# A zeros tile of its own, fewer zero products, the last pair's down products in two free banks, and new orders of the steps

## The diff under test

- `zeros`, a tile of 128 x 256, is filled first, and the zero products read it and not `kz`. The four groups of zero products have 14, 6, 3 and 3 members instead of 18, 10, 5 and 5, and the third stands ahead of the first transposes of x. The third and fourth groups no longer name a wait of their own.
- The down products of the last of the 12 pairs (`down` 22 and 23) leave `acc`. The new step `down_last` sums them block of rows by block of rows into two of the three `ffn` banks, which nothing else uses any more by then. VectorE adds `acc` to x (`sum`) and then adds each bank.
- All five step lists are in a new order: other loads first, other splits on VectorE and GpSimd, scores and down products elsewhere.

```diff
--- before.py
+++ after.py
@@ -43,7 +43,7 @@
 RINGS = 2
 FBANKS = 3
 GBUF, HBUF = 3, 3
-WARM = (18, 10, 5, 5)
+WARM = (14, 6, 3, 3)
 LN_BLOCKS = ((0, 1), (1, 2), (2, 4))
 QPARTS = (slice(0, QH), slice(QH, H))
 FIXED = 8
@@ the step tables @@
-    "sp": [("x", 0), ("x", 1), ("w",), ("load", 0), ("x_other",), ("load", 4), ("load", 1), ("load", 3), ("cs",),
-           ("load", 7), ("load", 6), ("load", 8), ("load", 2), ("load", 5), ("load", 10), ("load", 12), ("load", 15),
...
+    "sp": [("x", 0), ("x", 1), ("w",), ("x_other",), ("load", 0), ("load", 3), ("load", 1), ("load", 7), ("cs",),
+           ("load", 9), ("load", 2), ("load", 4), ("load", 6), ("load", 5), ("load", 10), ("load", 8), ("load", 15),
...
-    "pe": [("warm", 0), ("warm", 1), ("xT", 0), ("warm", 2), ("xT", 1), ("warm", 3), ("proj", 0), ("proj", 1),
-           ("gate", 0), ("up", 0), ("xT_other",), ("gate", 1), ("kvo",), ("up", 1), ("wq",), ("T1", 0), ("gate", 2),
-           ("up", 2), ("kT",), ("T1", 1), ("down", 0), ("down", 1), ("S", 0, 0), ("gate", 3), ("S", 0, 3), ("up", 3),
...
-           ("down", 14), ("Tm", 3), ("sT", 2, 2), ("up", 10), ("sT", 3, 0), ("sT", 3, 1), ("down", 15), ("gate", 11),
-           ("sT", 3, 2), ("up", 11), ("sT", 2, 3), ("down", 16), ("sT", 3, 3), ("down", 17), ("PV", 2), ("oT", 0),
-           ("down", 18), ("PV", 3), ("out", 0), ("down", 19), ("turn", 1), ("down", 20), ("down", 21), ("oT", 1),
-           ("down", 22), ("down", 23), ("out", 1)],
+    "pe": [("warm", 0), ("warm", 1), ("warm", 2), ("xT", 0), ("warm", 3), ("xT", 1), ("proj", 0), ("proj", 1),
+           ("gate", 0), ("xT_other",), ("up", 0), ("kvo",), ("gate", 1), ("T1", 0), ("up", 1), ("wq",), ("gate", 2),
+           ("kT",), ("up", 2), ("T1", 1), ("S", 0, 3), ("gate", 3), ("S", 1, 0), ("S", 0, 0), ("up", 3), ("down", 0),
...
+           ("down", 13), ("sT", 2, 1), ("down", 14), ("up", 10), ("sT", 3, 3), ("sT", 2, 3), ("gate", 11), ("oT", 0),
+           ("down", 15), ("sT", 3, 2), ("up", 11), ("sT", 3, 1), ("down", 16), ("PV", 2), ("PV", 3), ("out", 0),
+           ("down", 17), ("turn", 1), ("down", 18), ("down", 19), ("oT", 1), ("down", 20), ("down", 21), ("out", 1),
+           ("down_last",)],
-    "act": [("w_hi",), ("x_hi", 0), ("hi", 0), ("x_hi", 1), ("hi", 4), ("hi", 1), ("take", "proj", 0), ("take", "proj", 1),
-           ("hi", 7), ("hi", 3), ("router_exp", 0), ("tanh", 0), ("router_exp", 1), ("x_other",), ("hi", 2), ("q_hi", 0),
...
+    "act": [("w_hi",), ("x_hi", 0), ("x_hi", 1), ("hi", 0), ("hi", 3), ("hi", 1), ("take", "proj", 0), ("take", "proj", 1),
+           ("hi", 7), ("tanh", 0), ("router_exp", 0), ("router_exp", 1), ("x_other",), ("hi", 9), ("q_hi", 0), ("hi", 4),
...
-    "dve": [("stats", 0), ("mean", 0), ("stats", 1), ("mean", 1), ("xn", 0), ("xn", 1), ("x_lo", 0), ("stats", 2),
-           ("x_lo", 1), ("stats", 3), ("mean", 2), ("lo", 4), ("lo", 1), ("xn_other",), ("logits",), ("lo", 3),
-           ("rope_q_sum", 0), ("sg", 0), ("chosen",), ("gu", 0), ("q_lo", 0), ("weights", 0), ("lo", 7),
-           ("rope_q_sum", 1), ("weights", 1), ("lo", 6), ("rope_k",), ("sg", 1), ("shuffle", 0), ("rope_k_sum",),
-           ("hid", 0), ("k_parts",), ("q_lo", 1), ("h_lo", 0), ("lo", 5), ("gu", 1), ("sg", 2), ("hid", 1), ("lo", 10),
...
-           ("sg", 10), ("lo", 32), ("hid", 9), ("h_lo", 8), ("gu", 10), ("hid", 10), ("h_lo", 9), ("sg", 11), ("gu", 11),
-           ("lo", 35), ("hid", 11), ("h_lo", 10), ("o_lo", 0), ("o_tok", 1), ("o_lo", 1)],
+    "dve": [("stats", 0), ("mean", 0), ("stats", 1), ("mean", 1), ("xn", 0), ("xn", 1), ("stats", 2), ("x_lo", 0),
+           ("stats", 3), ("x_lo", 1), ("mean", 2), ("lo", 0), ("lo", 3), ("xn_other",), ("lo", 1), ("logits",), ("lo", 7),
+           ("rope_q_sum", 0), ("sg", 0), ("chosen",), ("gu", 0), ("q_lo", 0), ("lo", 4), ("weights", 0), ("rope_k",),
+           ("weights", 1), ("lo", 6), ("rope_k_sum",), ("rope_q_sum", 1), ("k_parts",), ("sg", 1), ("shuffle", 0),
+           ("q_lo", 1), ("gu", 1), ("sg", 2), ("hid", 0), ("max", 0, 3), ("gu", 2), ("max", 1, 0), ("max", 0, 0),
...
+           ("gu", 10), ("o_lo", 0), ("hid", 9), ("sg", 11), ("hid", 10), ("gu", 11), ("lo", 32), ("hid", 11),
+           ("o_tok", 1), ("lo", 35), ("o_lo", 1), ("h_lo", 11), ("sum",)],
@@ -147,7 +147,9 @@
 POOL_PIECES = {at[0] for name, *at in STEPS["pool"] if name == "lo"}
 POOL_HID = {at[0] for name, *at in STEPS["pool"] if name == "hid"}
 POOL_HLO = {at[0] for name, *at in STEPS["pool"] if name == "h_lo"}
+
 INTO_ACC = [step for step in STEPS["pe"] if step[0] in ("down", "out")]
+LAST = NPAIR - 1
 
 
 def program(nc, x, w_proj, w_out, experts, cos_sin, out):
@@ -194,6 +196,8 @@
         e_hi, e_lo = sb("e_hi", [P, SLOTS, PIECE], F32R), sb("e_lo", [P, SLOTS, PIECE], F32R)
         th, sg, hid, gu = sb("th", [P, 1, 2, TOK]), sb("sg", [P, 2, 2, TOK]), sb("hid", [P, 2, 2, TOK]), sb("gu", [P, GBUF, 2, TOK])
         h_hi, h_lo = sb("h_hi", [P, HBUF, 2, TOK], F32R), sb("h_lo", [P, HBUF, 2, TOK], F32R)
+
+        zeros = sb("zeros", [P, TOK], F32R)
 
         ring = [psum(f"ring{i}", 2) for i in range(RINGS)]
         ffn = [psum(f"ffn{i}") for i in range(FBANKS)]
@@ -216,7 +220,7 @@
         gate_full, up_full, tanh_done, sg_done, gu_done, hhi_done, acc_done = sems(
             "gate_full up_full tanh_done sg_done gu_done hhi_done acc_done")
         hid_by_dve, hid_by_pool, hlo_by_dve, hlo_by_pool = sems("hid_by_dve hid_by_pool hlo_by_dve hlo_by_pool")
-        orec_done, otok_done, oThi_done, result_done = sems("orec_done otok_done oThi_done result_done")
+        orec_done, otok_done, oThi_done, sum_done, last_full, result_done = sems("orec_done otok_done oThi_done sum_done last_full result_done")
 
         def wait_if(eng, semaphore, count):
 
@@ -240,6 +244,9 @@
 
         def f_bank(j, kind):
             return ffn[(2 * j + kind) % FBANKS][:].rearrange("p (n t) -> p n t", n=2)
+
+        def last_bank(b):
+            return ffn[(2 * NPAIR + b) % FBANKS][:, 0:D]
 
         def piece(tile, k):
 
@@ -418,7 +425,7 @@
                     nc.scalar.activation(qkv[:, b, :], slot(("proj", 0))[:, b * T:b * T + NPROJ], ACT.Copy).then_inc(proj_taken, 1)
                 elif name == "take" and at[0] == "kT":
                     wait_full(act, ("kT",))
-                    act.wait_ge(zero_done, 1)
+                    act.wait_ge(zero_done, 2)
                     nc.scalar.activation(kz[0:HS, 0, :], slot(("kT",))[0:HS, 0:T], ACT.Copy).then_inc(khi_done, 1)
                     nc.scalar.activation(kz[HS:P, 1, :], slot(("kT",))[HS:P, 0:T], ACT.Copy).then_inc(ring_by_act, 1)
                 elif name == "take":
@@ -470,6 +477,7 @@
             def k_rot_for(copies):
                 return k_rot[:].unsqueeze(2).to_broadcast([P, KB, copies, HD])
 
+            nc.vector.memset(zeros[:].bitcast(F32), 0.0).then_inc(zero_done, 1)
             nc.vector.memset(kz[:].bitcast(F32), 0.0).then_inc(zero_done, 1)
             nc.vector.memset(wgt[:], 0.0).then_inc(zero_done, 1)
             for name, *at in STEPS["dve"]:
@@ -520,7 +528,7 @@
                     nc.vector.reciprocal(nrec[:], nsum[:]).then_inc(nrec_done, 1)
                     dve.wait_ge(nrec_done, 1)
                     dve.wait_ge(sel_done, 1)
-                    dve.wait_ge(zero_done, 2)
+                    dve.wait_ge(zero_done, 3)
                     for b in range(OB):
 
                         columns = wgt[:, b, :].rearrange("p (i n) -> p i n", i=GE // 2)[:, :, 0:2 * NG]
@@ -598,10 +606,14 @@
                     weigh(dve, nc.vector, at[0], hid_by_dve)
                 elif name == "h_lo":
                     split_hidden(dve, nc.vector, at[0], hlo_by_dve)
-
-            dve.wait_ge(acc_done, len(INTO_ACC))
+                elif name == "sum":
+                    dve.wait_ge(acc_done, len(INTO_ACC))
+                    nc.vector.tensor_tensor(flat(xs[:, 0:OB, :]), acc[:], flat(xs[:, 0:OB, :]), ALU.add).then_inc(sum_done, 1)
+
+            dve.wait_ge(sum_done, 1)
             for b in range(OB):
-                nc.vector.tensor_tensor(xs[:, b, :], acc[:, b * D:(b + 1) * D], xs[:, b, :], ALU.add).then_inc(result_done, 1)
+                dve.wait_ge(last_full, b + 1)
+                nc.vector.tensor_tensor(xs[:, b, :], last_bank(b), xs[:, b, :], ALU.add).then_inc(result_done, 1)
 
         @block.tensor
         def _(pe):
@@ -646,10 +658,10 @@
                 if name == "warm":
                     if at[0] == 0:
                         pe.wait_ge(zero_done, 1)
-                    else:
+                    elif at[0] == 1:
                         pe.wait_ge(own_in[0], 16)
                     for _ in range(WARM[at[0]]):
-                        pe.matmul(acc[:, 0:TOK], kz[:, 0, 0:P], kz[:, 1, 0:TOK], start=True, stop=True)
+                        pe.matmul(acc[:, 0:TOK], zeros[:, 0:P], zeros[:], start=True, stop=True)
                 elif name == "xT":
                     b = at[0]
```

(65 more changed lines are left out.)

## What the kernel has to compute

```python
# x: (4, 512, 256); xn = layernorm(x) without gain or bias; the result is x + attention(xn) + experts(xn)
def _L0_attn_ref(x, w_attn, w_out):
    ...
    H, hd = (N_HEAD, HEAD_DIM)            # 16 heads of 16
    qkv = x @ w_attn
    q = qkv[..., :H * hd].reshape(B, T, H, hd).transpose(0, 2, 1, 3)
    k = qkv[..., H * hd:(H + 1) * hd].reshape(B, T, 1, hd).transpose(0, 2, 1, 3)
    v = qkv[..., (H + 1) * hd:].reshape(B, T, 1, hd).transpose(0, 2, 1, 3)
    ...
    q = q * cos + _rotate_half(q) * sin
    k = k * cos + _rotate_half(k) * sin
    scores = jnp.matmul(q, jnp.swapaxes(k, -1, -2)) * hd ** (-0.5)
    attn = jax.nn.softmax(scores, axis=-1)
    out = jnp.matmul(attn, v)
    out = out.transpose(0, 2, 1, 3).reshape(B, T, E)
    return out @ w_out

def _L0_ffn_ref(hidden_states, gate_kernel, gate_proj, up_proj, down_proj):
    ...
    router_logits = x2d @ gate_kernel                      # 32 experts
    routing_weights = jax.nn.softmax(router_logits, axis=-1)
    routing_weights, selected_experts = jax.lax.top_k(routing_weights, TOP_K)   # 8
    routing_weights = routing_weights / jnp.sum(routing_weights, axis=-1, keepdims=True)
    ...
    w0 = jax.lax.ragged_dot(sorted_inputs, gate_proj, group_sizes)   # width 96
    w1 = jax.lax.ragged_dot(sorted_inputs, up_proj, group_sizes)
    inter = jax.nn.silu(w0) * w1
    expert_out = jax.lax.ragged_dot(inter, down_proj, group_sizes)
    ...
    output = jnp.einsum('BKE,BK->BE', per_token, routing_weights)
```

## The kernel as it stood

| | us |
|---|---|
| median of 3 runs | 104.28 |
| lowest, highest | 104.15, 113.04 |
| profiled execution, its own time | 104.34 |
| its span, slowest core | 102.6 |
| spans of the 8 cores | 100.3 to 102.6 |
| busy PE / DVE / ACT / POOL | 93.6 / 72.4 / 62.6 / 47.8 |

### Its profile

The page is one execution under the profiler, slowest core; times in us unless marked ns, Lnnn a source line. Parts: engine busy times, 40 slices in busy tenths (PEclk is TensorE's granted clock), DMA queues, the critical chain, the costliest instruction groups (busy, mean ns, idle before and its releaser), DMA issues.

```text
span 102.6 us, 2603 instructions; the slowest of 8 cores (100.3 to 102.6 us)
## 1 busy us (share of the span) xinstructions
PE 93.6 (91%) x752; PEld 84.7 (83%) x752; DVE 72.4 (71%) x132; ACT 62.6 (61%) x109; POOL 47.8 (47%) x52
## 2 busy tenths in 40 slices
PE   0999999598999999997999999998999999999930
PEld 0999999498998999996999997784999999569930
DVE  4533999999997989984989493955299989510420
ACT  5007879759693329759906679447997898641100
POOL 5126899002899995917794222007969000040000
PEclk9999999999999999999999999999999999999995
DMA  1889999200537697930760000199000000000002
GB/s 31 110 283 372 303 310 291 99 3 0 199 63 184 165 272 232 229 103 0 224 188 0 6 0 0 14 256 220 31 0 0 0 6 0 0 0 6 0 12 94
DMA packets 6349, 11.05 MB, mean 108 GB/s; under 512 B 704, under 2 KB 1344, under 8 KB 6336
## 3 DMA queue, kind: packets, MB, share of 16 engines
q1 hardware_dynamic: 6336, 10.88, 37.9%
HBM read 10.62 MB, written 0.26 MB: 106 GB/s over the span
## 4 chain that ended last, share of the span: by engine, by line
PE 63%; DVE 9%; DMA 9%; issue 9%; ACT 5%; DVEq 1%; ACTq 0%; SPq 0%
PE ffn L640 24%; PE acc L615 13%; DMA raw<-experts 9%; PE ring L737 7%; PE ring L746 6%; PE acc L652 6%; PE ring L756 4%; DVE e_lo L278 3%; PE ring L726 2%; DVE sg L588 1%; ACT e_hi L392 1%; ACT th L460 1%; ACT probs L448 1%; DVE kz L473 1%; PE ring L765 1%
## 5 line engine op out<-in xcount | busy, mean ns | idle before, releaser
L278 POOL TENSOR_TENSOR e_lo<-raw,e_hi 128x512 fp32r<-128x512 f32 x16 | 20.6, 1304 | 22.2 <-ACT e_hi L392 22.2
L392 ACT ACTIVATE e_hi<-raw 128x512 fp32r<-128x512 f32 x36 | 21.7, 627 | 5.3 <-DMA raw<-experts 4.2
L564 DVE TENSOR_REDUCE qa<-ring 128x2 fp32r<-128x1024 f32 x16 | 19.4, 1223 | 6.7 <-PE ring L737 6.5
L448 ACT ACTIVATE probs<-ring 128x1024 f32<-128x1024 f32 x16 | 16.3, 1025 | 7.0 <-PE ring L746 6.7
L640 PE MATMUL ffn<-x_hi,e_hi 128*128 128x256 f32 x96 | 19.4, 283 | 0.0
L640 PE MATMUL ffn<-x_hi,e_lo 128*128 128x256 f32 x96 | 19.2, 281 | 0.0
L640 PE MATMUL ffn<-x_lo,e_hi 128*128 128x256 f32 x96 | 19.2, 281 | 0.0
L278 DVE TENSOR_TENSOR e_lo<-raw,e_hi 128x512 fp32r<-128x512 f32 x20 | 16.6, 838 | 2.3 <-ACT e_hi L392 2.3
L640 PEld LDWEIGHTS ffn<-x_hi,e_hi 128*128 128x128 f32 x96 | 15.8, 188 | 1.5 <-issue 0.2
L640 PEld LDWEIGHTS ffn<-x_lo,e_hi 128*128 128x128 f32 x96 | 14.7, 188 | 0.0
L640 PEld LDWEIGHTS ffn<-x_hi,e_lo 128*128 128x128 f32 x96 | 14.7, 188 | 0.0
(11 more groups left out here) (102 smaller groups left out, 139.9 us busy)
## 6 DMA issues: line engine op xcount, KB each, us to landing
raw<-experts SPq DMA_DIRECT2D x36, 256.0 KB, 4.8
w_raw<-w_proj SPq DMA_DIRECT2D x1, 320.0 KB, 5.6
xs<-x SPq DMA_DIRECT2D x2, 128.0 KB, 2.4
xs<-x SPq DMA_DIRECT2D x1, 256.0 KB, 6.6
wo_raw<-w_out SPq DMA_DIRECT2D x1, 256.0 KB, 4.5
out<-xs SPq DMA_DIRECT2D x2, 128.0 KB, 2.1
cs<-cos_sin SPq DMA_DIRECT2D x1, 64.0 KB, 6.9
```

The costliest lines, as they stand in the source:

```text
L278: on.tensor_tensor(e_lo[:, k % SLOTS, :], raw[:, k % RAWS, :], e_hi[:, k % SLOTS, :].bitcast(F32), ALU.subtract).then_inc(done, 1)
L392: nc.scalar.activation(e_hi[:, k % SLOTS, :], raw[:, k % RAWS, :], ACT.Copy).then_inc(hi_done, 1)
L448: nc.scalar.activation(to, slot(("sT", q, n))[:], ACT.Exp, scale=SCALE).then_inc(ring_by_act, 1)
L564: nc.vector.tensor_reduce(qa[:, b, head:head + 2, M_AT].bitcast(F32R), scores, AX.X, ALU.max, negate=True).then_inc(ring_by_dve, 1)
```

## Measured

Change in run time: +1.1%.

The changed kernel took 105.78 us (median of 6 runs, 105.47 to 106.54), the kernel before 104.56 us (median of 6, 104.11 to 113.04). The ratio is 1.0114, 95% interval 1.0080 to 1.0148: 1.1% slower, where 0.9% faster was forecast. 105.78 us also lies outside the range. Several of these kernels, the one before among them, have runs in which cores of a die show a granted clock near 0.83 and the time is about 113 us: these, and runs over 1.5% above the fastest of their kernel, are in the medians but not in the ratios, and since on the chip of the last three experiments all runs of the kernel before were such, those three are compared with the change.

A forecast was written before the change was run, and what follows sets the result against it. The prediction took the kernel as bound by TensorE in the middle (PE busy 91% of the span). 104.28 - 0.5 (front) - 0.5 (end) = 103.3 us, with the middle order neutral; range 101.9 to 104.8.

The forecast's parts named there:

- The step that failed: Wait for router weights at 19.71 us: loses part of the 1.0 us won in front; about as many VectorE operations; 0.5 kept.
- The start: Front of the kernel: smaller zeros tile and fewer zero products start projection near 9.0 us, not 10.05; 0.5 us kept.
- The end: After the last product: accumulator sum and first block's addition and store issue hide; saves 0.4 to 0.7 us, 0.5 taken.
- The middle: New order between the two ends: taken as neutral, though it may move the 1 to 2 us of waits either way.
- The way to the other side: TensorE pauses about 7.3 to 9.0 us, stays at 0.22 us pace into first expert products, late piece stalls order: 105.5 us.

The follow-up runs named there:

- the last three experiments: The change with GpSimd's pieces 2 and 10 held back (103.71, 103.73, 104.05, 112.08 us); with 38 zero products (106.54 us); and unedited (105.63, 106.55, 113.73, 113.89 us).

## Afterwards

### Why the prediction was wrong

**The main cause.** The change made the kernel 1.1% slower (105.78 against 104.56 us) because its new orders let GpSimd split three weight pieces in a row, from 15.4 to 19.6 us, at the very time when VectorE works on the chain to the router weights. Two VectorE operations with both inputs in SBUF were held up until a GpSimd split was through: the split of one weight piece took 1.77 us instead of 0.68, the selection of experts (128 x 64 elements) 1.30 instead of 0.21. That is 2.2 us on a chain that TensorE waits for. The router weights were transposed at 21.6 us in the mean of the cores, and at 20.0 before. With two of the three GpSimd pieces held back until that chain was through, and nothing else altered, both operations took 0.68 and 0.21 us, the weights came at 19.9 us, and the three fastest of its four runs took 103.7 to 104.1 us, where the two fastest of the change's four took 105.6 and 106.6 on the same chip. The mean span of the cores with a mean clock of 0.988 or more fell from 103.6 to 101.1 us.

In the Trainium skill, "SBUF — State Buffer", section "Who interferes with whom", a VectorE instruction with two SBUF inputs contends with a GpSimd instruction that reads SBUF, and whoever comes second is blocked until the first is done. The traces agree: the 0.21 us selection ended at 19.72 us, just after GpSimd's split at 19.64, and when the GpSimd pieces were held until the weights were written, the long durations moved to whatever VectorE operations stood beside them (0.22 became 1.32 us, 0.54 became 1.64).

**The step that failed.** The prediction said that part of the 1 us won at the start is lost in the wait for the router weights, since VectorE's chain has about as many operations ahead of it, and kept 0.5 us. The count of operations was about right (one more split; with the blocks taken away VectorE is busy for 13.5 us ahead of writing the weights, and for 13.1 before), but their durations were taken from the old neighbours; in the change it is busy for 15.7 us. The profile of before already held the warning: there a sum of 128 x 128 elements took 1.09 us beside GpSimd while one of 128 x 384 took 0.54 alone, and GpSimd's only split in this stretch, from 16.60 to 17.88 us, ended just before the selection began. This term came out as a loss of 1.6 us instead of a gain of 0.5.

**The start** was forecast to bring the projection 1.0 us forward, and this was right and even undersized for its first product: the zeros took 0.27 us, the zero products began at 1.60 us, and the first projection product came at 8.1 us in the mean instead of 9.6, so 1.5 us earlier. By the first expert product, though, only 0.7 us of it was left (10.8 us instead of 11.5). Part of that went into a new wait: VectorE's new order puts the statistics of the other half of x ahead of the low parts of the core's own x, and where that half landed late TensorE waited for these parts within the projection (1.0 us on core 3 of the change, 1.3 us on cores 0 and 5 with two pieces held back). And hardly anything of it reached the router weights even when the block was taken away: they came at 19.9 us against 20.0. In that kernel TensorE no longer waited for the weights but 1.1 us for the first part of the queries, which VectorE writes and which the new order asks for ahead of them. What bounds the kernel there is VectorE's chain, not the start of TensorE.

**The end** was right in mechanism and oversized. The forecast was 0.5 us, since only the second block's addition and store would be left behind the last product. From the last products to the end of the span it took 3.99 us instead of 4.33 in the mean, a gain of 0.34. The sum of the accumulator hid, but the first block's addition started 0.54 us after the sum, though its bank had been filled 0.6 us earlier by the modelled ends; why is open. Put alone into the kernel before, the new end gave no measurable gain (ratio 1.0063, interval 0.9988 to 1.0138), and the output projection then waited 0.6 us for the rounding of its input, on all eight cores; that this wait ate the gain is argued from the trace and not tested.

**The middle** was taken as neutral. From the router weights to the last products it became 77.8 us, from 77.3, although the first transposes of the queries (0.6 us) had moved ahead of the weights. That is 0.5 us on the clock of the span and about 1.1 us against the work that was left in the stretch; a new wait for the queries' row maxima (0.7 us) is part of it. With the block removed it was 77.4 us, against 77.7 in the change on the same chip, so some 0.3 us of this followed from the block and the rest belongs to the new order itself.

**What the change is worth without the block** comes out below the 1.0 us that was forecast: with two pieces held back the mean span in the trace was 101.4 us and that of the kernel before 101.6, and the cores with a mean clock of 0.988 or more took 101.1 us, those of the kernel before 101.9 on the same chip. The second pair is an indication only, as the cores of before are 19 out of 56, all from runs of about 113 us.

**The way to the other side** that the prediction named, a pause of TensorE ahead of the projection and a slow pace after it (105.5 us), exists but is not the main cause; that its time lies near the measured one is luck. With the old orders, the fewer zero products and the new end, 13 of 46 cores had a mean clock under 0.988, one of them 0.50 from 12 to 16 us after 1.8 us of waits; then the kernel took 106.8 us on a chip where before took 105.5, a ratio of 1.0144 (0.9992 to 1.0295). In the six runs of the change itself only 4 of 48 cores were below a mean clock of 0.988, and its three fastest runs, with none, still took 105.5 to 105.7 us. Putting the 38 zero products back into the change gave 106.5 us, no better. How often the clock falls differed between kernels and chips, so its share of the 1.2 us is not settled; it is small by these counts.

### What to carry to other kernels

When a change reorders work, do not carry the durations of VectorE operations over: look at which of them read two SBUF tensors, and at what GpSimd does at that time. An operation of 0.2 us can cost 1.3 us when a GpSimd split of 1.3 us starts just ahead of it, and a mere shift of GpSimd's work moves the cost to the next operation; what took it away here was a place behind the chain. Beside the same splits, an operation that reads PSUM and one SBUF tensor (`gu`, 128 x 512 elements) kept its 0.68 us. An earlier start is worth little when the next join is set by another engine: here 1.5 us became 0.1.

### What was not expected of the hardware

- The block acts in both directions: three GpSimd splits in a row took 4.28 us (1.43 each) with two VectorE operations beside them, and single ones at this place before the change 1.28 to 1.30 us.
- Casts with one SBUF input were held up too: two of 128 x 128 elements took 1.42 us beside GpSimd's split instead of 0.36, when the GpSimd pieces were held until the weights were written.
- A pause of TensorE of 1 to 2 us had no effect on the clock on most cores and halved it on others of the same run: in the kernel with old orders and fewer zero products, core 2 was busy for 1.6 us of the 4 between 6 and 10 us and kept its full clock, while core 1, busy for 2.3, fell to 0.50.
